# Two-layer attention kernel, first layer: the first pair of maxima matmuls of the next head but one moved into a head's values

## What was changed

The pair of `scores` for step 0 of head h + 2 goes into the values of head h, ahead of the last of the 8 key tiles, for h from 0 to 5. From head 1 on a head's steps hold only the 7 pairs that are left, each one place earlier, and the last step has none; head 0's steps still hold 8 pairs of head 1. VectorE reduces the moved pair after the output of the head before. The queue that loads the heads' rows waits, in head 0, for the last turned scores as well.

```diff
@@ sync
+                        if h == 0:
+                            sp.wait_ge(st_ready, sp.to_reg(b * HEADS * KT + KT))
@@ vector
                         if h < HEADS - 1:
-                            for t in range(QT):
+                            for t in range(0 if h == 0 else 1, QT):
                                 row_max(b, h + 1, t)
                             shifts(b, h + 1)
...
                         elif h >= 1:
                             output(b, h - 1)
+                        if h < HEADS - 2:
+                            row_max(b, h + 2, 0)
@@ tensor
-                def step(b, h, t, more):
+                def step(b, h, t):
+                    at = t if h == 0 else t + 1
+                    more = h < HEADS - 1 and at < QT
                     if more:
-                        scores(b, h + 1, t, 0)
+                        scores(b, h + 1, at, 0)
...
                     if more:
-                        scores(b, h + 1, t, 1)
+                        scores(b, h + 1, at, 1)
...
                     for k in range(KT):
+                        if k == KT - 1 and h < HEADS - 2:
+                            for c in range(2):
+                                scores(b, h + 2, 0, c)
                         pe.wait_ge(exp_done, b * HEADS * KT + h * KT + k + 1)
...
-                            step(b, h, t, h < HEADS - 1)
+                            step(b, h, t)
```

## What the kernel has to compute

```python
def _L0_conv_ref(x, gn_scale, gn_bias, qkv_w, qkv_b, proj_w, proj_b):
    B, C, H, W = x.shape                  # 8, 512, 32, 32
    num_heads = 8
    head_dim = C // num_heads             # 64
    N = H * W                             # 1024
    h = group_norm(x, gn_scale, gn_bias)
    hf = h.reshape(B, C, N)
    qkv = jnp.einsum('oc,bcn->bon', qkv_w, hf) + qkv_b[None, :, None]
    q, k, v = jnp.split(qkv, 3, axis=1)
    ...
    attn = jnp.einsum('bhcn,bhcm->bhnm', q * scale, k)
    attn = jax.nn.softmax(attn, axis=-1)
    out = jnp.einsum('bhnm,bhcm->bhcn', attn, v)
    out = out.reshape(B, C, N)
    out = jnp.einsum('oc,bcn->bon', proj_w, out) + proj_b[None, :, None]
    return x + out.reshape(B, C, H, W)

x = _L0_conv_ref(x, ...)
x = _L1_conv_ref(x, ...)                  # single-head attention over the same 1024 places
```

## Baseline

| what | value |
|---|---|
| median of 3 runs | 2694.16 us (2692.57 to 2699.08) |
| the profiled execution | 2693.95 us |
| its span in the trace | 2692.2 us |
| TensorE matmul, busy | 2616.0 us (97%) |
| VectorE, busy | 1810.1 us (67%) |
| ScalarE, busy | 945.8 us (35%) |
| GpSimd, busy | 1071.7 us (40%) |

### One profiled run, no edit

The page is one execution under the profiler, slowest core; times in us unless marked ns, Lnnn a source line. Parts: engine busy times, 40 slices in busy tenths (PEclk is TensorE's granted clock), DMA queues, the critical chain, the costliest instruction groups (busy, mean ns, idle before and its releaser), DMA issues. The chain is left out here.

```text
span 2692.2 us, 39409 instructions
## 1 busy us (share of the span) xinstructions
PE 2616.0 (97%) x13824; PEld 1823.3 (68%) x13824; DVE 1810.1 (67%) x2577; ACT 945.8 (35%) x1163; POOL 1071.7 (40%) x453
## 2 busy tenths in 40 slices
PE   6999999999999999999999999999979999999998
PEld 5665765765576567557665765765568888888887
DVE  5688479658847974885688479558864665556555
ACT  2353144224414422451353144224342342234322
POOL 0496079229806940990496079229800000000000
PEclk9999999999999999999999999999989999999999
DMA  4562554265345525543563554265333122322232
GB/s 140 173 149 84 167 133 109 88 198 133 98 139 156 130 87 182 119 93 122 170 149 88 167 132 108 87 200 130 99 130 106 62 81 67 105 70 76 72 98 78
DMA packets 149787, 321.29 MB, mean 119 GB/s; under 512 B 23056, under 2 KB 23696, under 8 KB 149648
## 3 DMA queue, kind: packets, MB, share of 16 engines
q1 hardware_dynamic: 147088, 319.18, 41.8%
q10 hardware_dynamic: 2560, 0.26, 0.1%
HBM read 178.60 MB, written 100.66 MB: 104 GB/s over the span
## 5 line engine op out<-in xcount | busy, mean ns | idle before, releaser
L273 POOL TENSOR_TENSOR acc<-acc,pt 128x1024 f32<-128x1024 f32 x384 | 913.4, 2379 | 30.1
L455 DVE TENSOR_REDUCE half_max<-ps 128x1 f32<-128x512 f32 x1024 | 656.0, 687 | 106.4 <-PE ps L596 106.4
L303 ACT ACTIVATE pt<-ps 128x1024 f32<-128x1024 f32 x512 | 523.4, 1027 | 359.2 <-PE ps L605 358.9
L273 POOL TENSOR_TENSOR acc<-pt 128x1024 f32<-128x1024 f32 x64 | 153.6, 2400 | 826.7 <-ACT pt L303 826.7
L596 PE MATMUL ps<-k_hi_rows,q_hi_rows 64*128 64x512 f32 x1024 | 457.7, 466 | 13.7 <-DVE half_max L455 11.0
L646 PE MATMUL ps<-pt,v_sb 128*64 128x512 f32 x2048 | 451.1, 593 | 0.0
L646 PEld LDWEIGHTS ps<-pt,v_sb 128*64 128x64 f32 x2048 | 145.7, 137 | 289.1 <-issue 267.9
L581 PE MATMUL ps<-ho,wqkv_hi 128*128 128x512 f32 x1024 | 323.2, 397 | 0.0
L605 PE MATMUL ps<-q_hi_rows,k_hi_rows 64*128 64x512 f32 x1024 | 314.6, 437 | 4.8 <-ACT pt L303 4.8
L596 PEld LDWEIGHTS ps<-k_hi_rows,q_hi_rows 64*128 64x128 f32 x1024 | 180.1, 183 | 185.7 <-DVE half_max L455 93.4
L605 PE MATMUL ps<-q_lo_rows,k_hi_rows 64*128 64x512 f32 x1024 | 271.2, 392 | 0.0
(11 more groups left out here) (110 smaller groups left out, 3758.9 us busy)
## 6 DMA issues: line engine op xcount, KB each, us to landing
k_hi_rows<-k_hi_scratch SPq DMA_DIRECT2D x128, 256.0 KB, 4.8
k_lo_rows<-k_lo_scratch SPq DMA_DIRECT2D x128, 256.0 KB, 4.4
ho<-o_stage SPq DMA_DIRECT2D x128, 256.0 KB, 3.5
xb<-x SPq DMA_DIRECT2D x36, 512.0 KB, 5.7
x_res<-x_scratch SPq DMA_DIRECT2D x66, 256.0 KB, 3.0
q_hi_scratch<-pt SPq DMA_DIRECT2D x64, 256.0 KB, 2.2
q_lo_scratch<-pt SPq DMA_DIRECT2D x64, 256.0 KB, 2.7
k_hi_scratch<-pt SPq DMA_DIRECT2D x64, 256.0 KB, 2.1
```

The lines of the kernel that those rows point to most:

```text
L273: nc.gpsimd.tensor_tensor(sums, pt[:, 0, :] if j == 1 else sums, pt[:, j, :], ALU.add).then_inc(acc_done, 1)
L303: nc.scalar.activation(pt[:, t, :], ps[:, bank:bank + 2, :].rearrange("p a n -> p (a n)"), ACT.Exp).then_inc(exp_done, 1)
L455: nc.vector.tensor_reduce(half_max[:, c * QT // 2 + t, half:half + 1], ps[:, c, :], AX_X, ALU.max, negate=True).then_inc(max_done, 1)
```

## Forecast, written ahead of the run

VectorE's reductions were taken to pace the steps, TensorE alone the values. (0.58 - 0.35) us x 6 heads x 8 images gave about 11 us slower, taken as 10: 2704 us, range 2691 to 2717 us.

## Timing with the edit

New time over old: 1.0058, so slower.

The changed kernel takes 2710.23 us (median of 6 runs, 2707.42 to 2716.59); the kernel before, with the runs made beside it, takes 2697.23 us. The ratio is 1.0058, with a 95% interval of 1.0047 to 1.0068: slower by 13 to 18 us. The quotient of the two medians is 1.0048, 13 us, at the lower end of that.

The account below looks back on a forecast made before the run.

Parts of the forecast that it names:

- the values pay 0.58 us a head: Values of heads 0 to 5: the moved pair's 0.22 us plus 0.35 us lost in turning, about 0.58 us a head.
- the price is a turn there and back beside the pair's own stream: Values: TensorE goes from 128 rows to 64 and back, 0.35 us lost, besides the pair's 0.22 us.
- the steps give back 0.35 us a head in heads 1 to 6: Only the last step loses its pair, so the sums come earlier: about 0.35 us saved a head.
- The start of the last step's turned scores: Last step of a head: begins at 442.87, just behind the exponential of two tiles before (442.82), and that stays.
- the sums in the kernel before waited for the maxima: End of a head's steps: sums began at 444.23 waiting for maxima; now they follow 0.1 us after scores ending near 443.75.
- The way to the other side: Turn mostly hidden behind weight loads (0.1 us), last step saves 0.55 us: 12 us off, 2682 us; faster by over 0.3%, 0.18.
- VectorE would have the maxima in time: Values: VectorE is done with the output by then, so the moved pair's maxima should come in time; no cost counted.
- the turn is one from 128 rows to 64: Values: TensorE's turn from 128 rows to 64 and back, priced at 0.35 us from head 7's sums between steps.

## Looking back

### Why the prediction was right, and where it was off

The main cause of the loss: two matmuls put between TensorE's value matmuls interrupt them, and the interruption costs 0.58 us in each of 48 heads (6 in each of 8 images), of which only 0.23 us is the pair's own streaming (the time in which its 512 columns pass) and 0.35 us is TensorE's turn to another kind of matmul and back. With those two matmuls left out, the kernel ran at 0.9955 of the time before; with them at 1.0058. The difference, 28 us, is 48 times 0.58 us; the traces of the two runs give 26 us, with a wait of 0.10 us that came in at some heads' start where the pair was left out.

- That the values pay 0.58 us a head: right. It was worked out from the sums that stand between the steps of the last head in the kernel before, where 1.67 us held six streams of 0.22 us. In the changed kernel, the way from the sums to the next head grew from 7.88 to 8.46 us.
- That the price is a turn there and back beside the pair's own stream: right. A second pair directly behind the first cost 11 us, the same pair ahead of another key tile 28 us.
- That the steps give back 0.35 us a head in heads 1 to 6: too much; it is 0.24 us, the pair's own stream and hardly more. The start of the last step's turned scores was right (9.08 us into the head, held by the exponential of two tiles before). But the first two pairs of matmuls there start 0.33 us apart (448.05 to 448.38), where the first pair's weights load only as it starts (448.04) and the second's ahead of it (448.15), and the others 0.23 us; I had taken 0.22 us for all four. This is the term that was mis-sized: (0.58 - 0.24) x 48 = 16 us instead of 11 us, and the time came out 13 us above by the medians, 13 to 18 us by the interval, where 10 was forecast for it.
- That the sums in the kernel before waited for the maxima: a misreading of the trace, which names VectorE there. They start 0.32 us behind the last turned scores (444.24 - 443.92; the second of that pair starts at 443.78 + 0.53 - 0.39, the modelled time of one), and 0.33 us behind them in the changed kernel (449.17 - 448.84), where the last reduction ends at 448.48. So there was no wait to win back.
- The way to the other side, a turn of 0.1 us and 0.55 us given back by the last step, would by its own terms have taken 11 us off, not 12. Neither came: the turn is 0.35 us, and 0.24 us is given back.
- That VectorE would have the maxima in time: right. The first reduction of the moved pair ends at about 457.35, and the next head's first matmul, at 457.63, follows the values no later than it did before the change, 0.07 us ahead of their modelled end in both kernels.
- That the turn is one from 128 rows to 64: the size was right, the name too narrow. Two matmuls with 128 rows and 64 columns, like the values, but in the scores' number format (float32r instead of float32), paid some 0.33 us as well; they added 36 us to the changed kernel, where their streams alone would have been 21 us. So the change of rows isn't needed for it. The Trainium skill, TensorEngine Tiling (Array Packing), section Key Properties, says that a change of the tiling mode drains TensorE. The trace agrees as far as it goes, with weight loads that stand idle for 0.81 us ahead of the moved pair, against 0.28 to 0.29 us between value matmuls; but the run with the same shape on both sides had the same 0.81 us and paid nearly the same; there the measurement decides. Whether the format itself, the single half of the columns that the two took, or a mode that the trace doesn't show is at work stays open.

Why the gain on the other side is so small: the moved pair took 1.28 us of reductions out of a stage that VectorE paces, but the seven steps that keep a pair still take 1.28 us each, and the last step begins when the exponential of two tiles before ends, 9.08 us into the head with the pair or without it; so only 0.24 us came off.

### What to carry to other kernels

A matmul moved into a stage where TensorE never waits, among matmuls of another kind, cost its own stream and a turn there and back (0.23 + 0.35 us here), so look for a round trip of the same kind elsewhere in the trace and take its price from the distance of the starts, not from busy times. Work taken out of a stage gives back only as much as the next chain behind the one relieved allows. If such a matmul must be moved, put it beside others of its kind: a second pair at the same place cost 0.24 us, one at a place of its own 0.58 us.

### What the runs showed of the hardware that I had not expected

A turn was paid at the same tile shape in another number format (0.33 us there and back for two float32r matmuls of 128\*64 between the float32 values), and also for a change of shape in the same format. But a change of format doesn't cost it everywhere. In the second layer, which is the same in both kernels, eight float32 transposes stand between float32r matmuls, all of them 128\*128 (kernel before):

```profile
2044.14 0.39 PE L1087 MATMUL ps<-l_pt_hi,vt_lo 128*128 128x512 f32 x1
2044.37 1.03 PE L1059 MATMUL ps<-l_ident,l_pr 128*128 128x128 f32 x8
2045.16 0.48 PE L1087 MATMUL ps<-l_pt_hi,vt_hi 128*128 128x512 f32 x1
2045.48 0.40 PE L1087 MATMUL ps<-l_pt_lo,vt_hi 128*128 128x512 f32 x1
```

From 2044.14 to 2045.48 are 1.34 us. Two streams of 0.23 us and eight transposes of 0.11 us (1.03 us less the 0.27 us of the last, over seven) are 1.33 us, so hardly anything is lost. A transpose is no product, so this doesn't settle what the 0.33 us come from; it suggests that the format alone isn't enough.

The change of shape shows in the changed kernel's timeline where early maxima pairs stand among the projections, both in float32r:

```profile
331.30 0.39 PE L586 MATMUL ps<-ho,wqkv_lo 128*128 128x512 f32 x1
331.62 0.50 PE L601 MATMUL ps<-k_hi_rows,q_hi_rows 64*128 64x512 f32 x2
332.05 0.73 PE L586 MATMUL ps<-ho,wqkv_hi 128*128 128x512 f32 x2
332.62 0.40 PE L586 MATMUL ps<-ho,wqkv_lo 128*128 128x512 f32 x1
```

From 331.30 to 332.62 are 1.32 us. Four streams of 0.23 us lie in it (one projection, the pair side by side, two projections), which leaves 0.40 us for the turn there and back.
